# The order of band normalisation, last apply round, unit fillers and y statistics in an attention and dynamic-convolution kernel

### What is the reference?

```python
def L0(x, w_phi, w_theta, w_g, w_mask):            # n = h*w//2, ic = c//2
    phi1 = softmax(conv1x1(x, w_phi).reshape(b, -1), axis=1).reshape(b, c, n)
    g1 = softmax(conv1x1(x, w_g).reshape(b, -1), axis=1).reshape(b, c, n)
    theta = conv1x1(x, w_theta).reshape(b, c, n)
    y = einsum('bcd,bdn->bcn', einsum('bcn,bdn->bcd', g1, phi1), theta)
    return einsum('bihw,oi->bohw', y.reshape(b, ic, h, w), w_mask)

def L1(x, w_qk, weight, temperature):
    q, k = split(conv(x, w_qk, stride 3), 2, axis=1); both l2-normalised per sample
    attn = correlation of padded q with k, 5 x 5 shifts
    ak = conv(attn, weight, 3 x 3); ak = ak / norm(ak)
    return relu(conv per sample(x, weight + ak * temperature, 3 x 3, pad 1))

x = x + L0(gn(x), ...)
x = x + L1(gn(x), ...)
```

### What was edited?

It alters only orders, who does which work, and the fillers.

- VectorE's half of the band is normalised after the reduction `gmx` instead of after the fourth chunk of logits; `finish(0)` moves ahead of chunks 4 to 7. Without logits in the step it stays ahead. The halo transfers go in the order (0, 1) in all steps with logits.
- TensorE: the seventh unit moves ahead of the transpose of the maximum; the matmul that spreads the maximum moves between the first and second turn of logits. The last apply round moves ahead of the weight correlation, and the units behind are redistributed.
- VectorE takes all eight chunks' x1 statistics and their total before it turns to the kernel's norm; ScalarE takes the last two x1 chunks before it squares the kernel.
- In the step without logits that still makes a kernel, 15 units instead of 12 go ahead of the strided convolution.
- In steps 0 and 1 more idle matmuls are issued, in more places, from other operands (the identity, 128 x 512).

```diff
@@ -378,7 +378,7 @@
                 if kern:
-                    halos(k, 1 - slot, (1, 0) if conv else (0, 1))
+                    halos(k, 1 - slot, (0, 1) if first else (1, 0))
                 if conv:
@@ -574,35 +574,35 @@
                     if not conv and first:
-                        keep_warm(n)
+                        for _ in range(n):
+                            nc.tensor.matmul(conv_ps[:, 0, :], ident, const_sb[:, 0:BANK], start=True, stop=True)
 
...
                 fill(3)
-                idle(1)
+                idle(2)
                 if first:
                     make_logits(t, slot, 1, used=kern)
-                fill(3)
-                idle(3)
+                fill(4)
+                idle(4)
                 if first:
...
                     turn_logits(t, 0)
-                    turn_logits(t, 1)
-                fill(1)
-                if first:
                     pe.wait_ge(max_across, per(t, 1, 1))
...
                                      ).then_inc(max_spread, 1)
-                fill(3)
+                    turn_logits(t, 1)
+                fill(2)
                 idle(2)
...
                     turn_logits(t, 3)
-                fill(1)
+                fill(2 if first else 5)
+                idle(1)
 
@@ -657,29 +659,34 @@
                 if kern:
+                    idle(3)
                     pe.wait_ge(k_shifted, per(k, 128, 128))
...
                     correlate_last()
-                fill(1)
-                if kern:
+                next(applied, None)
+                if not first:
+                    fill(1)
+                if kern:
+                    idle(1)
                     correlate_weight(k)
-                next(applied, None)
-                fill(1)
-                if kern:
+                    fill(1)
                     kernel_norms(k)
-                fill(2)
-                if kern:
+                    fill(2)
+                    idle(2)
                     place_kernel(k)
-                fill(1)
+                if not kern:
+                    idle(2)
                 if first:
...
                     column_mean(own[1][:, 0:1], ps_mean, y_own, t, y_mean)
+                fill(3)
+                idle(1)
+                if first:
+                    column_mean(spread[1][:], ps_var, y_spread, t, y_var)
                 fill(CHUNKS * K)
-                if first:
-                    column_mean(spread[1][:], ps_var, y_spread, t, y_var)
 
@@ -829,18 +836,19 @@
                 take_logits(3)
-                if kern:
+                if kern and not first:
                     normalise_band(k, 1 - slot)
-                for n in range(4, CHUNKS - 1):
+                finish(0)
+                for n in range(4, CHUNKS):
                     take_logits(n)
-                finish(0)
-                take_logits(CHUNKS - 1)
                 if first:
...
                                     ).then_inc(max_across, 1)
+                if kern and first:
+                    normalise_band(k, 1 - slot)
                 finish(1)
@@ -894,24 +902,26 @@
                     x_stats_norm(1 - slot, range(3, XPIECES))
-                x1_stats_bn(range(0, 4))
-                finish(5)
-                if kern:
-                    kernel_norm(k)
-                x1_stats_bn(range(4, 6))
-                if kern:
-                    make_kernel(k)
-                finish(6)
-                if kern:
-                    spread_kernel(k, 1 - slot)
+                x1_stats_bn(range(0, 6))
                 if first:
...
                     own_stats(1, y_link, y_own)
+                if not first:
+                    finish(5)
+                if kern:
+                    kernel_norm(k)
+                    make_kernel(k)
+                if first:
+                    finish(5)
+                if kern:
+                    spread_kernel(k, 1 - slot)
+                if first:
                     mean_offset(1, t, y_link, y_mean, mean[1], y_spread)
+                finish(6)
+                if first:
+                    variance(1, t, y_var, y_vareps)
                 finish(7)
-                if first:
-                    variance(1, t, y_var, y_vareps)
 
@@ -924,12 +934,14 @@
 
-            def normalise_band(b, slot):
+            def normalise_band(b, slot, halves):
 
...
                 act.wait_ge(y_neg, per(b, 1, 1))
-                A.activation(band[slot][0][0:64, :, 1:1 + W], x1[b % 3][0:64], ACT.Identity,
-                             bias=neg_mr[0:64], scale=rstd[1][0:64]).then_inc(band_own[0], 1)
+                for h in halves:
+                    own_rows = slice(64 * h, 64 * h + 64)
+                    A.activation(band[slot][h][own_rows, :, 1:1 + W], x1[b % 3][own_rows], ACT.Identity,
+                                 bias=neg_mr[own_rows], scale=rstd[1][own_rows]).then_inc(band_own[h], 1)
 
@@ -983,7 +995,7 @@
                 if kern:
-                    normalise_band(k, 1 - slot)
+                    normalise_band(k, 1 - slot, (0,))
                 if first:
@@ -1022,9 +1034,9 @@
                                  ).then_inc(corr_out, 1)
+                take_x1(3)
+                if kern:
                     square_kernel(k)
-                take_x1(3)
-                if kern:
                     spread_kernel(k, 1 - slot)
...
             run_steps(setup, step)
```

More of the change, by code:

```diff
@@ L679, in step @@
                     column_mean(own[1][:, 0:1], ps_mean, y_own, t, y_mean)
-                fill(CHUNKS * K)
+                fill(3)
+                idle(1)
                 if first:
                     column_mean(spread[1][:], ps_var, y_spread, t, y_var)
+                fill(CHUNKS * K)
             run_steps(setup, step)
@@ L896, in step @@
                     x_stats_norm(1 - slot, range(3, XPIECES))
-                x1_stats_bn(range(0, 4))
-                finish(5)
+                x1_stats_bn(range(0, 6))
+                if first:
+                    y_link(x1_stats_bn(range(6, CHUNKS)))
+                    own_stats(1, y_link, y_own)
+                if not first:
+                    finish(5)
                 if kern:
                     kernel_norm(k)
-                x1_stats_bn(range(4, 6))
-                if kern:
                     make_kernel(k)
-                finish(6)
+                if first:
+                    finish(5)
                 if kern:
@@ L907, in step @@
                 if first:
-                    y_link(x1_stats_bn(range(6, CHUNKS)))
-                    own_stats(1, y_link, y_own)
                     mean_offset(1, t, y_link, y_mean, mean[1], y_spread)
-                finish(7)
+                finish(6)
                 if first:
                     variance(1, t, y_var, y_vareps)
+                finish(7)
             run_steps(setup, step)
@@ L1024, in step @@
                                  ).then_inc(corr_out, 1)
-                    square_kernel(k)
                 take_x1(3)
                 if kern:
+                    square_kernel(k)
                     spread_kernel(k, 1 - slot)
```

### What did one profiled run look like?

How to read it: one execution, slowest core, us unless ns; L and a number is a source line. 1 busy time by engine, 2 the same in 40 slices (tenths; PEclk the granted TensorE clock), 3 DMA queues, 4 the chain that set the end, 5 groups by cost and what they waited for, 6 DMA issues and landing times.

```text
span 565.6 us, 8288 instructions
## 1 busy us (share of the span) xinstructions
PE 491.7 (87%) x3364; PEld 230.6 (41%) x3364; DVE 262.8 (46%) x681; ACT 172.8 (31%) x394; POOL 25.1 (4%) x37
## 2 busy tenths in 40 slices
PE   6986887599988999889988999889988999868996
PEld 2351545234633455234632455233542455212631
DVE  6667714563647424653646515464646113610131
ACT  1044532243432334133432333143432333303000
POOL 1000001000100001000100001000100000000000
PEclk9997998699998999789998899799998899989899
DMA  9606701761357512971356602972313603282334
GB/s 246 137 0 146 153 18 49 150 147 40 103 116 167 128 48 61 220 149 38 103 107 155 150 24 80 195 157 58 105 37 75 150 21 89 70 187 59 81 75 111
DMA packets 52724, 59.48 MB, mean 105 GB/s; under 512 B 5888, under 2 KB 43216, under 8 KB 51664
## 3 DMA queue, kind: packets, MB, share of 16 engines
q1 hardware_dynamic: 52688, 58.97, 45.2%
HBM read 17.98 MB, written 16.78 MB: 61 GB/s over the span
## 4 chain that ended last, share of the span: by engine, by line
PE 64%; DVE 21%; ACT 4%; SPq 4%; issue 4%; DMA 2%; POOL 0%; POOLq 0%; DVEq 0%
PE conv_ps L415 20%; PE wide L493 11%; DVE raw L814 6%; PE wide L482 6%; PE mats L513 5%; PE mats L529 5%; DVE bn L821 4%; PE wide L546 4%; ACT raw L996 4%; PE wide L467 3%; DVE band L728 3%; SPq L362 3%; PE conv_ps L430 2%; PE cols L425 2%; PE wide L503 2%
## 5 line engine op out<-in xcount | busy, mean ns | idle before, releaser
L415 PE MATMUL conv_ps<-band,conv_w 128*64 128x512 f32 x768 | 196.9, 637 | 0.0
L706 DVE SCALAR_TENSOR_TENSOR x<-conv_ps,x 128x512 f32<-128x512 f32 x64 | 43.9, 686 | 100.2 <-PE conv_ps L415 100.0
L415 PEld LDWEIGHTS conv_ps<-band,conv_w 128*64 128x64 f32 x768 | 49.3, 141 | 86.9 <-issue 85.0
L996 ACT ACTIVATE raw<-wide,neg_max 128x512 f32<-128x512 f32 x64 | 43.1, 685 | 99.5 <-DVE neg_max L847 80.3
L493 PE MATMUL wide<-band,weight_sb 128*64 128x462 f32 (+1 forms) x192 | 59.5, 776 | 8.5 <-DMA band<-band 5.3
L1013 ACT ACTIVATE x<-wide,mean_x 128x512 f32<-128x512 f32 x64 | 39.6, 685 | 63.9 <-PE wide L546 63.9
L931 ACT ACTIVATE band<-x,neg_mr,rstd 64x4096 f32<-64x4096 f32 x8 | 30.5, 3808 | 66.0 <-DVE neg_mr L827 66.0
L814 DVE TENSOR_SCALAR_CACHE_REDUCE raw<-wide 128x512 f32<-128x512 f32 x64 | 41.3, 686 | 12.7 <-PE wide L467 12.5
L513 PE MATMUL mats<-kT,qT 128*128 128x160 f32 x224 | 35.9, 322 | 6.6 <-DMA kT<-kT_ends 6.6
L821 DVE BATCH_NORM_STATS2 bn<-x 128x6 f32<-128x512 f32 x64 | 40.0, 680 | 1.5 <-ACT x L1013 1.3
L733 DVE BATCH_NORM_STATS2 bn<-xin 128x6 f32<-128x512 f32 x64 | 38.9, 679 | 2.5 <-DMA xin<-x 2.5
(11 more groups left out here) (93 smaller groups left out, 361.0 us busy)
## 6 DMA issues: line engine op xcount, KB each, us to landing
out<-x SPq DMA_DIRECT2D x128, 128.0 KB, 2.4
band<-band SPq DMA_DIRECT2D x32, 503.8 KB, 6.2
xin<-x SPq DMA_DIRECT2D x28, 512.0 KB, 8.5
kT<-kT SPq DMA_DIRECT2D x16, 196.0 KB
kT<-kT_ends SPq DMA_DIRECT2D x16, 196.0 KB
xin<-x SPq DMA_DIRECT2D x8, 192.0 KB, 4.2
weight_sb<-weights SPq DMA_DIRECT2D x1, 816.5 KB, 7.2
xin<-x SPq DMA_DIRECT2D x4, 128.0 KB, 5.4
```

The source lines that it names most:

```text
L415: mm = nc.tensor.matmul(conv_ps[64 * h:64 * h + 64, c % CONV_BANKS, :], conv_w[slot][:, h, kw, :], band[slot][h][:, PPC * c:PPC * (c + 1), ...
L706: V.scalar_tensor_tensor(y, conv_ps[:, c % CONV_BANKS, :].rearrange("p (g w) -> p g w", w=W), 0.0, y, ALU.max, ALU.add).then_inc(y_out, 1)
L996: A.activation(logits[:, r, i, :, IC * h:IC * (h + 1)], turned_in[:, i], ACT.Exp, bias=neg_max[:, i:i + 1], accum_out=part[:, i, n:n + 1]) ...
```

### How fast was the old version?

| | before |
|---|---|
| timed executions | 566.79 us (563.89 to 566.89) |
| profiled execution, its own time | 568.04 us |
| profiled execution, span | 565.6 us |
| granted TensorE clock, mean | 0.933 of full speed |
| TensorE matmul (PE) | 491.7 us busy, 87% |
| VectorE (DVE) | 262.8 us, 46% |
| ScalarE (ACT) | 172.8 us, 31% |
| GpSimd (POOL) | 25.1 us, 4% |
| eight convolution matmuls of the middle of a step, at 290.2 us | 1.94 us |
| chain that ended last | PE 64%, DVE 21%, ACT 4%, SP queue 4%, issue 4%, DMA 2% |

### What happened to the run time?

Change in run time: -7.8%.

The changed kernel takes 523.12 us (median of 4 executions, 518.73 to 524.03) against 566.73 us before (4 executions, 563.89 to 566.89): 43.6 us less, a ratio of 0.922 with a 95% interval of 0.917 to 0.928. The prediction was 541 us, with 530 to 556 us as its range.

What follows compares the result with a forecast made beforehand. TensorE was taken to bound the kernel; about 26 us over six steps, some 3 and 1.6 us gained elsewhere, less about 2 us for idle matmuls, made about 28 us, shortened a little for unseen waits: 541 us, between 530 and 556.

Steps and rivals of the forecast that it cites:

- What limits the kernel: Whole kernel: TensorE bounds it, busy 87% of the span, and lacks two waits of 2.1 us a step.
- the largest claim: Full step: TensorE's waits for the maximum and for x1's statistics both go, each put at about 3.8 us.
- What a wait costs: Full step: each 2.1 us TensorE wait, with the slower matmuls behind it, costs about 3.8 us.
- What comes back: Full step: late halos add a wait of up to 2 us and slow matmuls; placing the kernel waits about 1 us longer.
- the front's gain: Start of a full step: the wait for the maximum vanishes, 3.8 us, of which late halos leave 1 to 2 us.
- the end's: End of a full step: the wait for x1's statistics goes, 3.8 us, less about 1 us for placing the kernel.
- How the two parts add up: Full steps: front and end together gain 4 to 4.5 us a step, about 26 us over six steps.
- The small terms: Step 1 gains some 3 us, the last kernel step about 1.6 us; step 0's added idle matmuls cost about 2 us.
- The way to a slower kernel: Every step: late halos make the strided convolution wait 5 us at a low clock; about 573 us; chance of slower 0.06.

### Why the kernel gained 43.6 us where 25.7 were predicted

The main cause: in each full step TensorE had to wait twice, 2.07 us for the maximum of the logits (0.91 us in the first of the six) and 2.13 us for x1's statistics, and behind most of these waits its clock fell to half. The new order brings both results before TensorE asks for them. The step went from 63.66 to 56.41 us on average. The six full steps together went from 378.8 to 335.0 us, 43.8 of the 44.6 us by which the two profiled executions differ. The runs split the 7.25 us of a step:

| part of the 7.25 us | us a step | from |
|---|---|---|
| matmuls at a lower clock behind the waits | 3.50 | before 63.66, before with both waits filled by unused matmuls 60.16 |
| end of the step: last apply round and statistics earlier | 2.26 | 60.16, and the changed kernel with the front put back 57.90, both at full clock |
| front of the step: half band behind the maximum | 1.49 | 57.90, and the changed kernel 56.41 |

By time, filling the waits with unused matmuls alone took 547.9 us beside 564.6 us for before: 16.7 us are the clock's, 2.8 us a step. The 3.50 of the table is more because the profiled execution of before is one of its slower ones. The rest comes from TensorE doing useful work in place of waiting.

What limits the kernel. The prediction took TensorE and its two waits as the limit. That was right: after the change both waits are gone from a full step, which was the largest claim, and TensorE is busy for 54.25 of 56.1 us.

What a wait costs. It put each at 3.8 us, 2.1 of waiting and 1.7 of slow matmuls. The mechanism was right; the size of the slow part varies from step to step. Behind the end of the step the half clock lasted beyond the eight matmuls into the next logits (clock 0.50, then 0.76), and behind the maximum sixteen transposes took from 1.91 to 3.58 us. Both together cost 3.5 us a step on average in the profiled executions, near the 3.4 us assumed. The Trainium skill ("TensorE: Matmul & The Clock Gate", section HAM oscillation — how this bites in real kernels) describes a kernel that loses its full clock anew in every round of its loop because of a wait; this trace shows the same, with a clock of 0.50 in the 4.7 us behind a 2.13 us wait. The waits described there are longer, about 3 to 5 us, and come in every round; here 2.13 us was enough, but not each time: behind the last of the six the eight matmuls took 1.94 us.

What comes back. This is the step that failed. The prediction took 2 to 3 us off the front's gain for halos that land late, with slow matmuls behind the new wait, and 1 us off the end's for placing the kernel, and so came to 4 to 4.5 us a step. Measured was 7.25. The halos made TensorE wait in one full step only, for 1.2 us, and there they were ready 8.5 us after the half band, close to the 9 us of the estimate; in the others the convolution could start about 7.1 us after the half band. The wait for placing grew from 0.53 to 0.8 us, by 0.3 and not by 1. A wait of 1.0 us for ScalarE's exponentials at the third turn of the logits is new and was not foreseen; one of 0.53 us ahead of the strided convolution went with it. None of these waits of 1 us or so was followed by slow matmuls: the clock of the full steps is 1.00, even of the one with the 1.2 us wait. The term of the sum that was mis-sized is thus the give-back: some 3.3 us a step were expected, and about 1 us came (1.0 less 0.53, 0.3, and 1.2 in one of six steps). The sums give even less: 4.20 us of waits and 3.50 us of clock, less the 7.25 us gained, leave 0.45 us, and where the other half microsecond went is not shown. The six full steps were thus forecast to gain 26 us and gained 43.8 us.

How the two parts add up. The prediction summed them, with 1 to 2 us for the front and nearly 3 for the end. With the front put back alone the kernel took 532.0 us (8.9 more than the changed one, 1.5 a step), with the end put back alone 546.4 us (23.2 more, 3.8 a step). The front's net was of the forecast size, but for another reason: not 3.8 us less a late landing, but a wait of 2.07 us that in such a kernel has no slow matmuls behind it (1.91 us for the sixteen transposes in all six full steps). In the kernel before, the same transposes took 2.53 to 3.58 us in four of the five steps with that wait. So 11.5 us of the gain (9.4 us against the 564.6 us that the kernel before took beside these runs) are there as soon as either part is in, and the parts can't be summed. That the wait for the maximum is harmful only behind the other one was tried and fell: in the kernel before with only the wait at the end filled by unused matmuls (553.4 us), the transposes were slow, 3.04 to 3.49 us, in four of the five steps with the same 2.07 us, and at full pace in one. Why that wait is harmless in one kernel and not in the other stays open.

The small terms. Steps 0 and 1 together became 1.8 us shorter (109.8 to 108.0 us) where about 1 net was predicted; with the old idle matmuls in the changed kernel the time was 522.5 us, so that the new ones neither help nor cost by a measurable amount. The 2 us that the prediction charged for them do show early in the traces: with the old ones the maximum of step 2 comes 2.0 us sooner (116.2 against 118.2 us), but of this 1.2 us are left at the end. In the last step that makes a kernel the wait for the halos fell from 5.33 to 2.74 us as forecast, but from the end of the step before to the end of the kernel only some 0.7 us were gained (74.8 us before, 74.9 after, which hold one unit of 0.9 us more), where 1.6 were predicted: the units spent there are missing behind the placing, where TensorE now waits 1.95 us for the next result.

The way to a slower kernel, halos that are 5 us late at a low clock in every step, did not come about.

### What carries over to other kernels?

A wait of about 2 us on TensorE is worth more than itself where the clock row falls behind it: read the granted clock of the stretch behind each wait, and price the wait with the slow matmuls. Unused matmuls put into the wait show the clock's part by itself, and they can pay even when the order can't be changed; here they took 16.7 us off. Whether one wait is harmful can depend on the rest of the step, so take out the parts of a change one at a time and don't add up their gains. When the sum of a change has a give-back, check the slack to the moment at which the consumer really arrives: here 7.1 or 9 us from the half band to the landed halos decided whether there was a give-back at all.

### What was not expected of the hardware?

In the kernel before with only the wait at the end of the step filled by unused matmuls, the same wait of 2.07 us at the same place was followed by transposes at full pace (1.91 us) in one step and much slower (3.04 to 3.49 us) in the four after it. With the changed end of the step it was followed by full pace in all six full steps. The Trainium skill ("TensorE: Matmul & The Clock Gate", section What's actually happening) says that the gate follows how busy the array has recently been, and has two states, 1.2 and 2.4 GHz; the traces agree with the two levels (0.50 and 1.00).

Waits of 0.8 to 1.2 us, two or three of them a step, left the clock at 1.00 in all full steps of the changed kernel.
